# Graph attention in five layers on one core: weighed messages collected by fp32 products instead of bf16 thirds

## The edit

`collect` multiplies the fp32 one-hots with the whole fp32 messages, two products a tile (one for each window) where there were six. `ahot` becomes fp32. The two ACT conversions, the two DVE subtractions and their tiles and semaphores go. TensorE's wait for the third part becomes one for `weighted`; the wait for `summed` moves ahead of `weigh`, since `wtd` is now read by TensorE itself.

```diff
--- before.py
+++ after.py
@@ -853,7 +853,7 @@
         rank = [sb(f"rank{s}", [P, GE], BF16) for s in range(4)]
         hot = [sb(f"hot{s}", [P, 2, GE], BF16) for s in range(2)]
         off = sb("off", [P, 2, GE], BF16)
-        ahot = [sb(f"ahot{s}", [P, GROUP, 2 * P], BF16) for s in range(2)]
+        ahot = [sb(f"ahot{s}", [P, GROUP, 2 * P]) for s in range(2)]
         mid = [sb(f"mid{s}", [P, GROUP, D]) for s in range(2)]
         if i <= 1:
             ea = [sb(f"ea{s}", [2 * D, GE // 2]) for s in range(4)]
@@ -877,8 +877,6 @@
             closes = sb("closes", [R, P], BF16)
             tk1 = sb("tkO", [1, 2, P])
         wtd = [sb(f"wtd{s}", [P, GROUP, CW]) for s in range(2)]
-        res = [sb(f"res{s}", [P, GROUP, CW]) for s in range(2)]
-        parts = [sb(f"parts{s}", [P, 3, GROUP, CW], BF16) for s in range(3)]
         zero = sb("zero", [P, FW * CW])
         accS = sb("accS", [P, KR + FL, CW])
         DW = 128 if i == 3 else 64
@@ -895,8 +893,8 @@
         turned, ended, gaveE, carried, gaveC, lowered, exped, backed, alphad = (
             sem(n) for n in ("turned", "ended", "gaveE", "carried", "gaveC", "lowered", "exped", "backed", "alphad"))
         ended2, gaveE2, carried2, gaveC2, normed = (sem(n) for n in ("ended2", "gaveE2", "carried2", "gaveC2", "normed"))
-        weighted, high, rest, middle, low, ahots, summed, flushed, zeroed, kept = (
-            sem(n) for n in ("weighted", "high", "rest", "middle", "low", "ahots", "summed", "flushed", "zeroed", "kept"))
+        weighted, ahots, summed, flushed, zeroed, kept = (
+            sem(n) for n in ("weighted", "ahots", "summed", "flushed", "zeroed", "kept"))
         FEED = 32 if i <= 1 else 16
         MASK = 64 if i == 3 else 32
         GOT = 16 * GROUP
@@ -987,12 +985,6 @@
                     if i != 3 and r == 2 and within(xc, CHUNKS):
                         a.wait_ge(backed, xc + 1)
                         a.activation(alpha[xs][:, :, :].rearrange("p h t -> p (h t)"), psX[:, 256:256 + R], ACT.Copy).then_inc(alphad, 1)
-                    if within(k, GROUPS):
-                        a.wait_ge(weighted, k + 1)
-                        wait(a, summed, k * 2 - 4)
-                        a.activation(parts[ks % 3][:, 0, :, :], wtd[ks % 2][:, :, :], ACT.Copy).then_inc(high, 1)
-                        a.wait_ge(rest, k + 1)
-                        a.activation(parts[ks % 3][:, 1, :, :], res[ks % 2][:, :, :], ACT.Copy).then_inc(middle, 1)
                     if r == 1 and within(xc, CHUNKS):
                         a.wait_ge(lowered, xc + 1)
                         a.activation(Ex[:, :], Dx[:, :], ACT.Exp, scale=spec["scale"]).then_inc(exped, 1)
@@ -1117,6 +1109,7 @@
                     q = (ks % CG) * GROUP
                     w = alpha[ks // CG][:, :, q:q + GROUP]
                     src = gat[ks][:, :, msg:msg + CW]
+                    wait(v, summed, k * 2 - 2)
                     if HA == 1:
                         v.tensor_tensor(wtd[ks % 2][:, :, :], src, over(w[:, 0, :], 2, [P, GROUP, CW]), ALU.mult).then_inc(weighted, 1)
                     else:
@@ -1126,7 +1119,6 @@
                                         over(w.rearrange("p h j -> p j h"), 3, [P, GROUP, HA, C]), ALU.mult).then_inc(weighted, 1)
 
                 def collect_hot(k, ks):
-                    wait(v, summed, k * 2 - 2)
                     for j in range(GROUP):
                         last = v.tensor_scalar(ahot[ks % 2][:, j, :], psI[:, 0:2 * P], m["rel"][:, bass.ds(k * GROUP + j, 1)], None, ALU.is_equal)
                     last.then_inc(ahots, 1)
@@ -1176,10 +1168,6 @@
                     live = within(xc, CHUNKS)
                     if within(k - 2, GROUPS):
                         flush(k - 2, (ks - 2) % RING)
-                    if within(k - 1, GROUPS):
-                        v.wait_ge(middle, k)
-                        o = (ks - 1) % RING
-                        v.tensor_tensor(parts[o % 3][:, 2, :, :], res[o % 2][:, :, :], parts[o % 3][:, 1, :, :], ALU.subtract).then_inc(low, 1)
                     if r == 1 and live:
                         highest_links(xc, xs)
                     if i == 3 and r == 2 and live:
@@ -1190,8 +1178,6 @@
                         kc = k // CG if known(k) else it * 3 + (s - LAG) // CG
                         weigh(k, ks, kc)
                         collect_hot(k, ks)
-                        v.wait_ge(high, k + 1)
-                        v.tensor_tensor(res[ks % 2][:, :, :], wtd[ks % 2][:, :, :], parts[ks % 3][:, 0, :, :], ALU.subtract).then_inc(rest, 1)
                     if r == 0 and live:
                         highest(xc, xs, xq)
                     if r == 1 and live:
@@ -1246,16 +1232,15 @@
 
                 def collect(k, ks):
                     windows = load_windows(nc, m["winR"], k * GROUP, GROUP, mybir.EngineType.PE, FL - 1)
+                    pe.wait_ge(weighted, k + 1)
                     pe.wait_ge(ahots, k + 1)
-                    pe.wait_ge(low, k + 1)
                     for h in range(2):
                         at = [sum_rows(h, windows[FL * h + j]) for j in range(FL)]
                         pe.wait_ge(zeroed, k * 2 + (h + 1))
                         for j in range(FL * h, FL * h + FL):
                             for a in range(2):
-                                for part in range(3):
-                                    last = pe.matmul(at[j - FL * h][a], ahot[ks % 2][:, j, a * P:(a + 1) * P],
-                                                     parts[ks % 3][:, part, j, :], start=False, stop=False, skip_group_check=True)
+                                last = pe.matmul(at[j - FL * h][a], ahot[ks % 2][:, j, a * P:(a + 1) * P],
+                                                 wtd[ks % 2][:, j, :], start=False, stop=False, skip_group_check=True)
                         last.then_inc(summed, 1)
 
                 def give_ends(sem_in, value, sem_out):
```

## What the kernel has to compute

```python
m = xl[src] + xr[dst] + e
score = jnp.where(m > 0, m, NEG_SLOPE * m) @ att
smax = jax.ops.segment_max(score, dst, num_segments=N)
es = jnp.exp(score - smax[dst])
denom = jax.ops.segment_sum(es, dst, num_segments=N)
alpha = es / (denom[dst] + 1e-16)
out = jax.ops.segment_sum(alpha[:, None] * xl[src], dst, num_segments=N)
```

## The kernel as it stood

| | before |
|---|---|
| time, median of 3 runs | 17568.24 us (17565.96 to 17600.19) |
| the profiled execution's own time | 17598.44 us |
| its span | 17596.6 us |
| TensorE matmuls busy | 7751.8 us (44%), 102,759 |
| TensorE weight loads busy | 6442.1 us (37%), 102,760 |
| VectorE busy | 9605.6 us (55%), 20,900 |
| ScalarE busy | 6396.0 us (36%), 8,884 |
| GpSimd busy | 7763.1 us (44%), 7,987 |
| instruction queues q8 and q14 | 1,546 packets, 21.03 MB |

### Its profile

One profiled execution on the slowest core, in us unless ns is written; L12 is line 12 of the kernel. 1 busy time (PEld: TensorE's weight loads), 2 busy tenths in 40 slices (PEclk: granted clock), 3 DMA queues, 4 the chain that ended last, 5 costly groups with the idle time before them and its releaser, 6 DMA issues. The chain is left out here.

```text
span 17596.6 us, 315648 instructions
## 1 busy us (share of the span) xinstructions
PE 7751.8 (44%) x102759; PEld 6442.1 (37%) x102760; DVE 9605.6 (55%) x20900; ACT 6396.0 (36%) x8884; POOL 7763.1 (44%) x7987
## 2 busy tenths in 40 slices
PE   2355555544555555333333345444444543344442
PEld 1244444434444444323333333333333333333332
DVE  9255555564555555544444453566565535555554
ACT  0143343333433343244444422444444224444440
POOL 0344444434444454255555523555555145555541
PEclk9666656555665666555555555555555555555555
DMA  0222222222222222111111112222222122222220
GB/s 19 69 51 53 52 52 53 52 46 51 52 51 52 52 53 51 32 43 41 41 42 41 41 40 85 57 57 57 57 57 57 53 77 58 58 57 58 59 53 20
DMA packets 748090, 899.90 MB, mean 51 GB/s; under 512 B 384317, under 2 KB 428608, under 8 KB 746064
## 3 DMA queue, kind: packets, MB, share of 16 engines
q0 software_dynamic: 254432, 379.04, 10.2%
q1 hardware_dynamic: 492112, 499.83, 9.9%
HBM read 788.55 MB, written 89.63 MB: 50 GB/s over the span
## 5 line engine op out<-in xcount | busy, mean ns | idle before, releaser
L958 POOL DMA_INDIRECT ds_gat<-table_d,ds_idx x1568 | 1532.1, 977 | 1706.8 <-DVE ds_wtd L1121 903.9
L958 POOL DMA_INDIRECT es_gat<-table_e,es_idx x1568 | 1526.3, 973 | 1647.0 <-DVE es_wtd L1124 707.4
L958 POOL DMA_INDIRECT as_gat<-table_a,as_idx x1568 | 1527.4, 974 | 1643.5 <-DMA as_idx<-in_srcT 1068.2
L958 POOL DMA_INDIRECT bs_gat<-table_b,bs_idx x1568 | 1528.3, 975 | 1634.1 <-DMA bs_idx<-idx_d 1134.3
L958 POOL DMA_INDIRECT cs_gat<-table_c,cs_idx x1568 | 1532.0, 977 | 1410.2 <-DVE cs_wtd L1124 585.6
L1242 PE MATMUL es_psM<-dstW_e,es_hot 128*128 x9408 | 611.5, 231 | 1482.3 <-issue 1205.7
L1242 PE MATMUL ds_psM<-dstW_d,ds_hot 128*128 x9408 | 658.1, 246 | 1337.5 <-issue 1024.8
L1242 PE MATMUL cs_psM<-dstW_c,cs_hot 128*128 x9408 | 437.6, 167 | 1552.6 <-issue 1474.1
L1242 PEld LDWEIGHTS es_psM<-dstW_e,es_hot 128*128 128x128 bf16 x9408 | 502.3, 122 | 1604.8 <-issue 1600.8
L1242 PEld LDWEIGHTS ds_psM<-dstW_d,ds_hot 128*128 128x128 bf16 x9408 | 555.5, 132 | 1445.9 <-issue 1436.2
L1257 PE MATMUL bs_psA<-bs_parts,bs_ahot 128*128 128x65 bf16 x9408 | 648.8, 229 | 808.9 <-issue 783.1
(11 more groups left out here) (749 smaller groups left out, 22952.4 us busy)
## 6 DMA issues: line engine op xcount, KB each, us to landing
as_rank<-rel_d SPq DMA_DIRECT2D x196, 256.0 KB
as_ea<-in_eaT SPq DMA_DIRECT2D x196, 256.0 KB
bs_rank<-rel_d SPq DMA_DIRECT2D x196, 256.0 KB
bs_ea<-in_eaT SPq DMA_DIRECT2D x196, 256.0 KB
cs_rank<-rel_d SPq DMA_DIRECT2D x196, 256.0 KB
ds_rank<-rel_d SPq DMA_DIRECT2D x196, 256.0 KB
es_rank<-rel_d SPq DMA_DIRECT2D x196, 256.0 KB
table_e<-et_st SPq DMA_DIRECT2D x50, 544.0 KB
```

The source lines that it names most:

```text
L958: g_.indirect_dma_start(gat[s][:, j, :], None, table, bass.IndirectOffsetOnAxis(ap=idxS[s][:, j:j + 1].bitcast(U32), axis=0)).then_inc(got ...
```

## Forecast, written ahead of the run

The prediction took a cycle through TensorE, VectorE and the gathers as the bound, with no engine full. Gains of 0.7 and 0.3 us, TensorE net nothing, made 1.0 us over 980 groups, about 0.95 ms: 16,650 us, range 15,700 to 17,700.

## Timing with the edit

About level: a run takes 0.38% more time than it did.

The changed kernel took 17649.7 us (median of 10 runs, 17616.58 to 17684.36), the kernel before 17583.56 us (11 runs, 17564.04 to 17627.65). The ratio is 1.0038, with a 95% interval of 1.0027 to 1.0048: slower by 0.4%, where 5% faster was forecast.

A forecast was written before the change was run, and what follows sets the result against it.

The forecast's parts named there:

- priced as four bf16 passes: In collect, an fp32 product would take 0.3 us, so collect 4.8 us a group instead of 3.6, 1.2 us more.
- The fewer instructions were to pay for the longer passes: In collect, 32 instruction pairs instead of 48 would give back some 1.3 of 4 us starved time a group.
- Late instructions were put down to the gathers: TensorE's waits with no semaphore in layer a, about 4 us a group, were read as instructions arriving late during gathers.
- `weigh` was to free the buffer for the next gathers: In layer a, VectorE flushes, makes the third part (0.69 us), then weighs, and only that frees the next gathers' buffer.
- Taking one subtraction off the path from flush to weigh and one off the scores: On VectorE, the third part would give 0.7 us a group and the other subtraction perhaps 0.3 us.
- ScalarE's conversions nothing: ScalarE's two conversions were taken to lie mostly beside the cycle, with no gain counted for them.
- to cancel on TensorE, net nothing: In collect, 1.2 us a group of longer passes was about paid for by some 1.3 us less starving.
- The rival in the prediction, 18,500 us: TensorE's length sets the cycle, starved time stays, fp32 passes add 1.2 us a group; slower was given 0.16.

## Review

### Why the prediction was wrong

The main cause of the outcome: the change has two effects of half a millisecond with opposite signs, and both are far smaller than the work that they move. The forecast had 1.0 us a group gained and nothing lost, and came to 5% faster; single runs show about half a microsecond a group gained and as much lost, and the kernel came out 0.4% slower. That 17649.7 us still lies under the upper end of the forecast's range, 17,700 us, is no merit of its reasoning. With the conversions alone taken out (six bf16 products a tile kept, in which the message's first part stands for all three) the kernel took 17169.14 us where the kernel before took 17638.24 us on the same chip, 469 us less. With the fp32 products put in besides, as the change does, the time is back at 1.0038 of before: from 0.973 to 1.004, about 0.5 ms, is the price of the fp32 products.

- **An fp32 product was priced as four bf16 passes, 0.3 us, and collect at 4.8 us a group.** This is the step that failed first: a product took 0.44 us, and collect 7.09 us a group, where the unstarved bf16 collect takes 2.7 to 2.9 us: 4.2 us more, not 1.2. The profile before had the right price: an fp32 product of 128 columns held the loader for 0.41 us. Four times the 0.075 us of a bf16 product was taken in its place, though nothing showed that this held for 65 columns. After, weight loads ran end to end, 6.90 us of the 7.09 us, 0.22 us for each of the 32 records: the load is as long with 65 columns as with 128. The Trainium skill ("TensorE: Matmul & The Clock Gate", section on Fast Weight Load) says that the fast load is on for 128 weights when the input type is not FP32; the trace agrees: 0.90/12 = 0.075 us between the loads of bf16 weights, 0.22 us for each of two loads of an fp32 product. Four passes are what the Trainium skill names for true FP32 ("FP8 and Floating Point Precision", TensorE Precision Notes); counting passes alone gave the wrong price.
- **The fewer instructions were to pay for the longer passes, since a third fewer would starve.** The direction held in layers a and b (waits for instructions fell from 5.9 to 3.9 us a group in a), but not the reason. With the conversions out, six bf16 products a tile and four differ by 41 us, so the number of instructions is worth almost nothing. In the traces the time in which TensorE's instructions come late depends on the gathers: some 110 records of loads and products still come at full pace after a group's gathers begin, the next ones late until the gathers have ended, and with longer products the 110 last longer.
- **Late instructions were put down to the gathers.** This reading holds in the traces. In all eight kernels 98 to 100% of the stretches in which TensorE's loads and products come late begin while GpSimd issues gathers. They end about 1.7 us after the last one (2.4 us with small gathers), and they last 4 to 7 us with 8 gathers in a row and 14 to 20 us with 16. The bytes are not what matters: with gathers of 8 rows in place of 128 (49 MB moved, not 379 MB) the stretches stayed, and the time was 1.008 of before. That the gathers are the cause, and not only go with it, is not shown by a run.
- **`weigh` was to free the buffer for the next gathers, so that a subtraction less ahead of it would speed up the round.** In the few microseconds of layer a that were read `weigh` does release the gathers, but over the layer (1200 to 3800 us) GpSimd waited 836 us for the load of the row numbers and only 118 us for `weigh`, and that load waits for TensorE's expand. In c, d and e `weigh` releases most gathers.
- **Taking one subtraction off the path from flush to weigh and one off the scores was to give 1.0 us a group, and ScalarE's conversions nothing.** Removing all conversions gave 469 us in 980 groups, 0.48 us a group: the right sign and half the size. ScalarE's share was not beside the path: before, TensorE waited 6.68 us at a time for ScalarE's one-hots in layer d, and ScalarE takes up a group's one-hots only after its second conversion, which waits for VectorE. No run separates its conversions from VectorE's subtractions.
- **The longer products and the fewer instructions were to cancel on TensorE, net nothing.** This step failed with the first: alone, beside the kept conversions, the fp32 products cost 137 us; with the conversions gone, about 0.5 ms. The two parts do not add. In each the longer collect first fills time in which TensorE waited anyway. Before, TensorE stood idle for 2.2 to 5.8 us a group between collect and the next expand, and in a and b it was starved inside collect. After, that idle time is 0.1 to 0.6 us. Once it is used up, TensorE's own order (collect, expand and the late stretch) is the cycle, with 7.4 and 9.5 of 16.9 us in layer a and 7.5 and 6.3 of 14.8 us in c, and what the lighter VectorE and ScalarE could give is not seen.
- **The rival in the prediction, 18,500 us, was named with its reason:** the fp32 passes add to TensorE's order. The reason held in part, the size did not, because 3.4 to 5.2 us of gap a group in c, d and e took the 4.2 us in.

No single shortening came through in full: with two fp32 products a tile made into four bf16 ones, some 5 us a group of TensorE's products went and 0.6 us of the time; with seven of eight one-hots left out besides, 2.8 us of VectorE's work went and 0.35 us of the time. In layers a and b the late stretches fit this. A group's 8 gathers take GpSimd 10 us (0.95 us each and 0.30 us between them), and from their start to 1.7 us after their end TensorE gets only some 110 of a group's 176 or 208 records at full pace. By estimate these 11.7 us and the rest of the records, 2 to 5 us, come near the 15 to 17 us that a group takes there in every kernel, and a product made shorter within that time is waited for at its end. No run tests this, as none has fewer gathers. In layer d of the kernel before the stretches fill only 2% of the time; what holds the round there when products are short stays open. So does by what means the gathers delay TensorE's instructions; neither the bytes that they move nor TensorE's register addresses do.

### What to carry to other kernels

Price an fp32 product by a row of an fp32 product, weight load included: with 128 weight columns and about 64 moving ones it cost as much as seven bf16 products, so three-way bf16 splitting (six bf16 products against two fp32 ones) was the shorter way on TensorE. Before counting removed work as removed time, write down for each layer where the engine that the change lengthens is idle, as that idle time takes the price first and the gain with it. When busy shares are all below 55%, test one part of the change at a time: here each part moved the time by under 3%, and the parts did not add. Where an engine waits with no semaphore behind it, lay the start and the end of these waits beside what every other engine does, and see whether they grow with it, before one run rules a cause out.

### What the runs showed of the hardware that was not expected

TensorE's instructions come late while GpSimd issues indirect gathers, with no semaphore behind it. Some 103 to 115 records of loads and products after a row of gathers begins, they come in ones to fours on a grid of 0.70 to 0.73 us, until about 1.7 us after the last gather has ended (2.4 us where a gather fetches 8 rows). With 8 gathers in a row this takes 4.3 to 4.6 us on average in the kernels with fp32 products and 5.8 to 7.1 us in those with bf16 ones, with 16 in a row 14.3 to 19.7 us. In layer a it makes up 24 to 45% of the time. It is there without any register addresses on TensorE (4.6 us) and with an eighth of the gathers' bytes (4.6 us). The Trainium skill ("Runtime: NRT & Kernel Launch", section on instruction fetch mechanics) has instructions fetched in blocks of 16 KiB, and the trace agrees: the packets of the instruction queue q8 carry 16,384 bytes and take 0.98 us (median of the changed kernel). But the stretches do not end with such a packet: in the changed kernel none of them ends within 1 us after one has landed, where 6% of points of time do.

VectorE's one-hots cost the same in fp32 and bf16 (0.473 and 0.472 us for 128x256 read from PSUM), so the wider type was free there.
